# Tiles of the sparse feed forward's batch 0 issued inside the last attention batch, and a reordered head of the first phase

**Profiler page.** How to read it: one execution, slowest core, us unless ns; L and a number is a source line. 1 busy time by engine, 2 the same in 40 slices (tenths; PEclk the granted TensorE clock), 3 DMA queues, 4 the chain that set the end, 5 groups by cost and what they waited for, 6 DMA issues and landing times.

```text
span 1849.2 us, 34128 instructions
## 1 busy us (share of the span) xinstructions
PE 1733.0 (94%) x11314; PEld 1312.1 (71%) x11314; DVE 1156.4 (63%) x3577; ACT 882.6 (48%) x1556; POOL 549.6 (30%) x698
## 2 busy tenths in 40 slices
PE   5999999987999999689989999889999999999997
PEld 3566566654788878556656665578888888888886
DVE  4788788875677777778878887255333434333332
ACT  1566666663444343256656666343433333333332
POOL 2123233344233342412222223123232323323232
PEclk8799999997999999789999999789999999999999
DMA  4334333340111221322333322342131112123110
GB/s 121 82 94 106 92 97 97 85 140 24 46 36 34 68 66 35 87 76 77 91 86 88 88 77 71 114 137 76 69 116 70 70 59 69 60 69 115 59 69 12
DMA packets 106222, 144.46 MB, mean 78 GB/s; under 512 B 10969, under 2 KB 74409, under 8 KB 106025
## 3 DMA queue, kind: packets, MB, share of 16 engines
q1 hardware_dynamic: 106056, 142.37, 26.4%
HBM read 79.32 MB, written 17.04 MB: 52 GB/s over the span
## 4 chain that ended last, share of the span: by engine, by line
PE 73%; DVE 10%; issue 5%; ACT 4%; DMA 3%; SPq 2%; POOL 2%; DVEq 0%; ACTq 0%; POOLq 0%
PE f_out L1908 11%; PE f_gate L1897 10%; PE f_up L1897 10%; PE a_t L1009 9%; PE a_work L923 9%; PE a_o L1026 8%; PE a_s L997 3%; PE f_out L1491 3%; SPq L555 2%; DVE a_masked L844 2%; PE a_misc L1045 2%; PE f_gate L1458 2%; PE f_up L1458 2%; PE a_misc L1038 1%; PE f_misc L1883 1%
## 5 line engine op out<-in xcount | busy, mean ns | idle before, releaser
L844 DVE CUSTOM_DVE_ANT_0 a_masked<-a_s,key_mask 128x512 bf16<-128x512 f32 (+3 forms) x1024 | 453.5, 486 | 109.1 <-PE a_s L997 101.4
L743 ACT ACTIVATE a_probs<-a_t 128x512 f32<-128x512 f32 x640 | 359.3, 594 | 209.3 <-PE a_t L1009 205.5
L644 POOL TENSOR_SCALAR_AFFINE_SELECT a_probs<-a_probs 128x256 f32<-128x256 f32 (+1 forms) x384 | 174.3, 486 | 594.3 <-ACT a_probs L743 594.3
L997 PE MATMUL a_s<-a_k_stack,a_q_stack 64*128 64x512 f32 (+3 forms) x1024 | 307.2, 383 | 19.9 <-DMA a_k_stack<-a_pk_hi 10.1
L1703 POOL TENSOR_TENSOR f_hT_lo<-f_hidden,f_hT_hi 128x512 fp32r<-128x512 f32 x144 | 185.5, 1288 | 443.0 <-ACT f_hT_hi L1753 443.0
L1009 PE MATMUL a_t<-a_q_stack,a_k_stack 64*128 64x512 f32 (+3 forms) x1024 | 280.7, 368 | 15.1 <-issue 5.3
L1009 PEld LDWEIGHTS a_t<-a_q_stack,a_k_stack 64*128 64x128 f32 x1024 | 161.7, 192 | 173.1 <-ACT a_probs L743 89.2
L1840 DVE TENSOR_TENSOR f_silu<-f_silu,f_comb_rows 128x512 f32<-128x512 f32 x128 | 93.8, 733 | 243.2 <-ACT f_silu L1750 243.1
L1753 ACT ACTIVATE f_hT_hi<-f_hidden 128x512 fp32r<-128x512 f32 x144 | 91.1, 633 | 254.8 <-DVE f_hidden L1847 252.0
L1026 PE MATMUL a_o<-a_probs,a_v_ones 128*32 128x512 f32 (+3 forms) x2048 | 188.0, 465 | 12.4 <-POOL a_probs L644 12.4
L997 PEld LDWEIGHTS a_s<-a_k_stack,a_q_stack 64*128 64x128 f32 x1024 | 169.3, 196 | 39.9 <-DVE a_row_max L844 22.9
(11 more groups left out here) (195 smaller groups left out, 3452.6 us busy)
## 6 DMA issues: line engine op xcount, KB each, us to landing
f_comb_rows<-comb_rows SPq DMA_DIRECT2D x64, 512.0 KB, 5.4
a_q_stack<-a_pk_hi SPq DMA_DIRECT2D x128, 128.0 KB, 2.7
a_q_stack<-a_pk_lo SPq DMA_DIRECT2D x64, 128.0 KB, 2.7
a_k_stack<-a_pk_hi SPq DMA_DIRECT2D x64, 128.0 KB, 2.7
stream<-a_normed SPq DMA_DIRECT2D x16, 512.0 KB, 2.9
f_x_in<-stream SPq DMA_DIRECT2D x16, 512.0 KB, 4.8
f_x_res<-stream SPq DMA_DIRECT2D x16, 512.0 KB, 3.9
a_x_in<-_attn_hidden_states_dram SPq DMA_DIRECT2D x8, 512.0 KB, 4.0
```

Source lines behind the costliest of these rows:

```text
L644: return nc.gpsimd.affine_select(out=blocks, in_=blocks, compare_op=ALU.is_ge, fill=0.0, base=0, pattern=[[0, count], [1, P]], channel_mul ...
L743: nc.scalar.activation(probs[g % 2][:, pair, unit, :], t_bank[u % 2][:], ACT.Exp, scale=SCALE).then_inc(exp_done, 1)
L844: last = nc.vector.tensor_tensor_reduce(masked[u % 2][:, col:col + keys], s_bank[u % 2][:, col:col + keys], k.key_mask[:, S - keys:], 1.0, ...
L997: last = nc.tensor.matmul(s_bank[u % 2][:, col:col + keys], q[:, qt * P:(qt + 1) * P], key[:, 0:keys], start=i == 0, stop=True, skip_group ...
```

**Timings so far.**

| | before |
|---|---|
| time, median of 3 runs | 1848.25 us (1841.61 to 1861.11) |
| the profiled execution | 1850.93 us, span 1849.2 us |
| PE busy | 1733.0 us (94%) |
| DVE busy | 1156.4 us (63%) |
| ACT busy | 882.6 us (48%) |
| POOL busy | 549.6 us (30%) |
| chain of work that ended last | PE 73%, DVE 10%, issue 5%, ACT 4%, DMA 3%, SPq 2%, POOL 2% |

**Task.**

```python
x = L0_attn_hidden_states                                  # (8, 512, 256)
x = _layernorm(x + _L0_attn_ref(x, W_qkv, b_qkv, W_dense, b_dense))
    # 16 heads of 16, causal, softmax(q k^T * HD**-0.5) v, then dense
x = _layernorm(x + _L0_ffn_ref(x, w_gate, w_up, w_down))
    # h = silu(x @ w_gate) * (x @ w_up), width 1024
    # of each four neighbours of h keep the two largest in magnitude
    # h_sparse @ w_down
x = _layernorm(x + _L1_attn_ref(x, Wq, Wk, Wv, Wo))        # 16 query, 4 key heads
x = _layernorm(x + _L1_ffn_ref(x, gate_w, Wg, Wu, Wd, sWg, sWu, sWd))
```

**Modification.** In the head of the first attention, ScalarE and VectorE take the halves of x ahead of those of the weights. SyncE issues the query moves alone; the key moves are issued by ScalarE, behind the split of the output weights. The load of the second x stands ahead of them.

At the end of the first attention, x of the feed forward's batch 0 is turned in slots 16 to 21 (into the attention's work banks), its eight tiles are issued by TensorE in slots 24 to 41, their silu by ScalarE in slots 26 to 42, their product by VectorE in slots 27 to 42, and x of batch 1 is turned in slot 43. Slots 40 to 43 are new: they stand between the steps behind the last score. The weight splits move: high halves on GpSimd at slots 8 to 31 (before: 10 to 31, three a pair of units), low halves of set 0 on GpSimd at 15 to 18, the others on VectorE at 24 to 37 (before: all twelve on VectorE at 22 to 33). The bank order and places in memory are changed to fit. The feed forward's own batch 0 keeps only the comparison, count and mask of its first four tiles.

```diff
+HIGH_SLOTS = ((8, 10, 11, 12), (20, 21, 22, 23), (27, 28, 30, 31))
+LOW_SLOTS = ((15, 16, 17, 18), (24, 25, 26, 28), (33, 35, 36, 37))
+TILE_SLOTS = ((24, 26, 27), (27, 29, 30), (30, 32, 33), (33, 35, 36), (36, 38, 39), (39, 40, 40), (40, 41, 41), (41, 42, 42))
...
         if before is None:
             load_first_x(sp)
             load_weights(sp)
+            load_x(1)
             ones_row(sp, 0)
-            move_first(sp)
+            move_first_of(sp, "q")
         ones_row(sp, 1)
...
     def scalar_program(act):
         if before is None:
+            for step in front_steps[:HC]:
+                front_high(act, 0, 0, step)
             split_packed_high(act)
-            for step in front_steps:
+            for step in front_steps[HC:]:
                 front_high(act, 0, 0, step)
+            split_output_high(act)
+            act.wait_ge(blanked[0], 32)
+            move_first_of(act, "k")
...
         over_batches(act, body, PEELED)
+        phase.lend("scalar", SLOTS, act)
         copy_values(B - 1, NG - 1)
+        phase.lend("scalar", SLOTS + 1, act)
         for c in range(HC):
-            turn_attn(B - 1, c)
+            turn_attn(B - 1, c, last_work)
+        phase.lend("scalar", SLOTS + 2, act)
...
     def steps(n, has_prev, has_next):
-
+        if not has_prev:
+            return [("compare", 0), ("count", 0), ("mask", 0)]
...
+    def silu_tile(act, n, s, j):
+        at = n * TILES + (s * FOUR + j)
+        act.wait_ge(gate_psum, at + 1)
+        reached(act, h_done, at - 1)
+        nc.scalar.activation(silu[j % 2][:], gate_bank[j % 2][:], ACT.Silu).then_inc(silu_done, 1)
...
+    for c, (turn_at, high_at, low_at, dense_at) in enumerate(((16, 17, 17, 19), (19, 20, 20, 21))):
+        lend("tensor", turn_at, lambda pe, c=c: turn_x(pe, 0, c))
+        lend("scalar", high_at, lambda act, c=c: turn_x_high(act, 0, 0, c))
+        lend("vector", low_at, lambda dve, c=c: turn_x_low(dve, 0, 0, c))
+        lend("tensor", dense_at, lambda pe, c=c: pe.wait_ge(xT_lo, c + 1))
...
+    for i, (tile_at, silu_at, hidden_at) in enumerate(TILE_SLOTS):
+        s, j = divmod(i, FOUR)
+        lend("tensor", tile_at, lambda pe, s=s, j=j: tile(pe, 0, 0, s, j))
+        lend("scalar", silu_at, lambda act, s=s, j=j: silu_tile(act, 0, s, j))
+        lend("vector", hidden_at, lambda dve, s=s, j=j: hidden_tile(dve, 0, s, j))
+    lend("scalar", 41, lambda act: size_set(act, 0, 0))
     for c in range(HC):
-        early["tensor", 30 + c] = [lambda pe, c=c: turn_x(pe, 0, c)]
-        early["scalar", 31 + c] = [lambda act, c=c: turn_x_high(act, 0, 0, c)]
-        early["vector", 34 + c] = [lambda dve, c=c: turn_x_low(dve, 0, 0, c)]
+        lend("tensor", 43, lambda pe, c=c: turn_x(pe, 1, c))
+        lend("scalar", 42, lambda act, c=c: turn_x_high(act, 1, 1, c))
+        lend("vector", 43, lambda dve, c=c: turn_x_low(dve, 1, 1, c))
```

More of the change, by code:

```diff
@@ L429, in attention_phase @@
     o_bank, misc = bank["o"], bank["misc"]
+    last_work = t_bank if before is None else work
     w_loaded = sem("w_loaded")
@@ L580, in move_first, with move_first_of, load_x @@
             move_stack(sp, first_uses, 0, which, t)
+    def move_first_of(eng, which):
+        for t in range(4):
+            move_stack(eng, first_uses, 0, which, t)
     def sync_program(sp):
+        def load_x(n):
+            sp.wait_ge(xT_psum, n * HC)
+            sp.dma_start(x_in[:], batch_rows(x_dram, n)).then_inc(x_loaded, 16)
         if before is None:
@@ L601, in move_shift @@
                              shift[2 * a:2 * a + 2, :].bitcast(F32)).then_inc(shift_in, 16)
[L603 to L607, removed]
+        if before is not None:
+            load_x(1)
         move_shift(0, 0, 0)
@@ L723, in shift_rows, with turn_attn @@
             nc.scalar.activation(shift[:], misc[0:GH, :], ACT.Copy, scale=-1.0).then_inc(shift_row, 1)
[L725 removed]
+        def turn_attn(m, c, banks=work):
             act.wait_ge(aT_psum, m * HC + (c + 1))
[L727 removed]
+            nc.scalar.activation(aT[0][:, c, :], banks[bank_of["turn_attn", c]][:], ACT.Copy).then_inc(aT_hi, 1)
         def copy_values(m, g):
@@ L873, in dense @@
             bank = bank_of["dense", i]
-            nc.vector.tensor_tensor(norm.summed[:, two, :], work[bank][:].rearrange("p (t d) -> p t d", t=2),
+            nc.vector.tensor_tensor(norm.summed[:, two, :], banks[bank][:].rearrange("p (t d) -> p t d", t=2),
                                     x_res[:, two, :], ALU.add).then_inc(work_read[bank], 1)
@@ L908, in vector_program @@
         over_batches(dve, body, PEELED)
+        phase.lend("vector", SLOTS, dve)
         turn_out(B - 1, NG - 1)
+        phase.lend("vector", SLOTS + 1, dve)
         for c in range(HC):
-            turn_attn(B - 1, c)
+            turn_attn(B - 1, c, last_work)
+        phase.lend("vector", SLOTS + 2, dve)
         for i in range(TT // 2):
-            dense(B - 1, i)
+            dense(B - 1, i, last_work)
+        phase.lend("vector", SLOTS + 3, dve)
         for i in range(TT // 2):
@@ L928, in halves, with take @@
         return [lambda c, h=h: pick(h, c) for h in pair]
-    def take(pe, where, step):
+    def take(pe, where, step, banks=work):
         bank, before = where[step]
         reached(pe, work_read[bank], before)
-        return work[bank]
+        return banks[bank]
     def put_away(pe, where, step):
@@ L1046, in shift_turn, with turn_attn @@
             last.then_inc(shift_psum, 1)
-        def turn_attn(m, where, c):
-            bank = take(pe, where, ("turn_attn", c))
+        def turn_attn(m, where, c, banks=work):
+            bank = take(pe, where, ("turn_attn", c), banks)
             pe.wait_ge(misc_read, m * NG + 2 * (c + 1))
@@ L1053, in turn_attn, with dense @@
             last.then_inc(aT_psum, 1)
-        def dense(m, where, i):
+        def dense(m, where, i, banks=work):
             if i == 0:
@@ L1058, in dense @@
                     put_away(pe, where, ("turn_attn", c))
-            bank = take(pe, where, ("dense", i))
+            bank = take(pe, where, ("dense", i), banks)
             for t in range(2):
@@ L1125, in attention_phase @@
     signals = {"read": t_psum, "read_count": (B - 1) * SLOTS + 1, "banks": max_done, "banks_count": B * SLOTS,
-               "empty": [(exp_done, B * SLOTS), (o_copied, B * NG), (misc_read, B * NG)]}
+               "empty": [(exp_done, B * SLOTS), (o_copied, B * NG), (misc_read, B * NG)],
+               "work": [(work_read[c], last_uses["turn_attn", c][1]) for c in range(HC)],
+               "last_work": [(work_read[c], last_uses["turn_attn", c][1] + 2) for c in range(HC)]}
     phase = Phase(norm, early, signals, sync=sync_program, gpsimd=gpsimd_program, scalar=scalar_program,
@@ L1279, in split_low, with split_low_on_pool, bank_for_x, size_set @@
             last.then_inc(w_lo, 1)
+    def split_low_on_pool(pool, s, piece):
+        pool.wait_ge(w_hi, s + 1)
+        from_raw, halves = split_piece(s, piece)
+        last = nc.gpsimd.tensor_tensor(halves[1], from_raw, halves[0].bitcast(F32), ALU.subtract)
+        if piece == FOUR - 1:
+            last.then_inc(w_lo, 1)
+    def bank_for_x(m, c):
+        return up_bank[c] if isinstance(m, int) and m == 0 else turn_bank[c]
     def turn_x_high(act, m, par, c):
         act.wait_ge(xT_psum, m * HC + (c + 1))
-        nc.scalar.activation(xT[0][par][:, c, :], turn_bank[c][:], ACT.Copy).then_inc(xT_hi, 1)
+        nc.scalar.activation(xT[0][par][:, c, :], bank_for_x(m, c)[:], ACT.Copy).then_inc(xT_hi, 1)
+    def silu_tile(act, n, s, j):
[3 more added lines that the diff above has]
+        nc.scalar.activation(silu[j % 2][:], gate_bank[j % 2][:], ACT.Silu).then_inc(silu_done, 1)
+    def size_set(act, n, s):
+        act.wait_ge(h_done, n * TILES + (s * FOUR + FOUR))
+        reached(act, cmp_done, set_number(n, s))
+        nc.scalar.activation(size[:], hidden[s][:], ACT.Abs).then_inc(size_done, 1)
+    def hidden_tile(dve, n, s, j):
+        at = n * TILES + (s * FOUR + j)
+        reached(dve, lo_done, n * TILES + (s * FOUR + MASK_ORDER.index(j) + 1 - TILES))
+        dve.wait_ge(up_psum, at + 1)
+        dve.wait_ge(silu_done, at + 1)
+        nc.vector.tensor_tensor(hidden[s][:, j, :], silu[j % 2][:], up_bank[j % 2][:], ALU.mult).then_inc(h_done, 1)
     def scale_rows(act, m):
@@ L1297, in turn_x, with load_x @@
         if isinstance(m, int) and m == 0:
-            pe.wait_ge(before.signals["banks"], before.signals["banks_count"])
+            sem_of_bank, uses = before.signals["work"][c]
+            pe.wait_ge(sem_of_bank, uses - 1)
+        if isinstance(m, int) and m == 1:
+            pe.wait_ge(*before.signals["last_work"][c])
         reached(pe, xT_lo, (m - 1) * HC + (c + 1))
         for t in range(TT):
-            last = nc.tensor.transpose(turn_bank[c][:, t * P:(t + 1) * P], x_in[:, t, c * P:(c + 1) * P], k.ident[:])
```

(41 more changed lines are left out.)

80 lines of the change are left out of this document (42 added, 38 removed).

**Forecast.** It took TensorE to bound the first attention except at its two ends. Boundary 19.5 - 8 - 3 - 1 = 7.5 us plus 5.5 us in the head gave 13 us: 1835 us, 8 times in 10 between 1815 and 1850.

**Effect.** New time over old: 1.0033, so close to no change.

The changed kernel takes 1855.37 us (median of 20 runs, 1850.82 to 1865.60) against 1848.92 us (median of 20 runs, 1841.61 to 1861.11): the ratio is 1.0033, with a 95% interval of 1.0017 to 1.0050. It is 6.4 us slower, where 13 us faster was forecast, and lies above the forecast range of 1815 to 1850 us. The profiled execution took 1856.0 us, its span is 1854.3 us.

A forecast was written before the change was run, and what follows sets the result against it.

The forecast's parts named there:

- The head: Start of the first attention: the first score comes 5 to 6 us earlier, and 5.5 us reach the end.
- splitting x ahead of the weights: Head of the first attention: takes 1.2 us of VectorE out of the chain to the first score.
- The other 4 us: Head: two queues leave about six issues instead of eleven ahead of the last key landing, some 4 us less.
- The tiles in the attention: Last attention batch: batch 0's eight tiles leave 19.5 us behind the norm and cost some 8 us in their new place.
- the loads: Last attention batch: five silus between exponentials, two table loads each, 12.8 us of ScalarE, 3 us on the path.
- the hole at 430 to 435 us: Last attention batch: TensorE busy only 0.84 us of 5 behind a full GpSimd; 4 us to be won back.
- the slow clock: Last attention batch: TensorE busy 4.34 us of 5 at clock 0.50; about 4 us to be won back.
- The start of batch 1: Feed forward: batch 1 starts behind comparison and mask on VectorE, at a cost of perhaps 1 us.
- The forecast's strongest way to a slower kernel: Boundary: all 12.8 us of loads hold the exponentials, no hole fills, masks cost 8 us; about 1864 us.

**Why the prediction was wrong.**

Below, "the stretch" is the time from the end of the sixth norm scale of the first attention to the end of the first norm scale of the feed forward, in the one traced execution of each kernel: 145.5 us before, 149.8 us after.

**The main cause.** The feed forward's eight tiles of batch 0 took 19.55 us behind the attention's last norm, and putting them into the last attention batch earned nothing. The part up to batch 1's first tile grew by 12.7 us. A new wait for the masks left TensorE idle for 9.39 us, and the way from that tile to the first down product grew by 9.6 us. The work behind it took 1.6 us more, its first part at the lower clock. That is 23.9 us for 19.55, a loss of 4.3 us. Two costs of the early tiles are shown by runs: table loads between silu and exponential (with Copy in silu's place the stretch fell from 149.8 to 145.6 us) and masks with no tile beside them (with the masks earlier, 146.6 us). With both gone the stretch fell to 139.9 us, and the time from 1.0033 of the kernel before to 0.9993, level with it, at 1848.7 us; by these ratios the two costs are some 7 us.

A third cost is in what made room for the tiles. In the changed kernel the feed forward's x is turned in the banks that the attention's output product needs; with x turned behind that product the stretch was 147.1 us. That making room costs by itself is shown by the times: with all eight tiles back behind the norm the kernel took 1.0025 of the time before, and with the weight splits back in their old places too, 1.0034 (1.0017 to 1.0050), as slow as with all tiles early. The forecast had no term for this.

**The head: 5.5 us forecast, about 1 us measured, and that not clear of noise.** Of the 1.2 us from splitting x ahead of the weights 1.0 us came (the projections start at 14.77 in place of 15.80 us). The other 4 us, from moving the keys on a second queue, did not. That term was too large from the start: eleven issues less six are five, at 0.65 us each 3.3 us and not 4. The count of issues was right, five or six on the key queue in place of eleven; what was missed is that two queues do not begin together. SyncE's queue began with the queries when their projections were done; ScalarE's could only begin at 25.11 us, behind the last key projection and the split of the output weights. Before, the same first key issue began at 27.59 us, so it came 2.5 us earlier, 1.0 us of it by the earlier projections. That was given back: six key issues of the first group took 5.02 us up to the last one's start plus 3.89 us to land, against 3.25 us up to that start plus 3.16 us before, while both queues issued and moved at once. SyncE's own issues slowed too once ScalarE's stood beside them, from 0.61 to 0.65 us each to two in 2.17 us:

```profile
25.83 0.61 SPq L559 DMA_DIRECT2D a_q_stack<-a_pk_lo  x1
26.48 2.17 SPq L559 DMA_DIRECT2D a_q_stack<-a_pk_hi  x2
```

The first score starts at 34.06 us, against 34.05 us. The Trainium skill, "DMA: Bandwidth & Descriptors", "Issuing engines are not separate DMA queues", says that a second issuing engine saves only the time on the sequencer, since all run on the same 16 DMA engines. The trace agrees, and adds that this time was not saved either: issues of 0.61 us on SyncE before (27.59 to 31.45 us) became 0.74 to 1.38 us on ScalarE.

**The tiles in the attention: 8 us net plus 3 us for the loads forecast, 12.7 us measured.** This step was off by less than 2 us. The forecast counted 8 us of idle time to be filled (4 us of the hole at 430 to 435 us and 4 us elsewhere) and 4 us to be won back from the slow clock. In all 3.1 us of idle time were filled (17.7 us idle before, 14.6 us after). TensorE's busy time grew by 15.8 us for tiles that had been busy for 19.2 us, so 3.4 us came back with the clock, which rose from 0.84 to 0.93 over this part. The hole itself closed (TensorE was busy 0.84 us of 430 to 435 us before, 4.55 us after), but new waits opened in its place: for VectorE ahead of the turned x (0.60 and 1.87 us), and for exponentials behind table loads. With Copy in silu's place, and so without the loads, the part was 8.3 us longer than before, near the forecast 8 us; the table loads cost 4.2 us in that trace, and 3 were forecast.

**The start of batch 1: "perhaps 1 us" forecast, 11 us measured (9.6 us to the first down product, 1.6 us behind it).** This is the step that failed most, and that turned a gain into a loss. The comparison and mask of batch 0 were taken as a small delay of batch 1's tiles. But batch 1's tiles did not wait for them; the down product behind the second tile did. Before, four tiles of batch 0 stood on TensorE while VectorE compared and masked the other four. With all eight moved, the chain of 2.4 us of comparison, 4.0 us of count and 0.7 us of first mask on VectorE, then one high and one low half, stood alone behind the last norm, for 9.39 us. With the masks earlier the wait was 2.47 us, but the last norm came 2.4 us later behind the count, so that run gave back 3.2 us of the stretch. The forecast's strongest way to a slower kernel (about 1864 us) had 8 us for the masks, near the 9.4 us of idle time, and all 12.8 us of the loads with no hole filled, where the loads cost 4.2 us and the hole closed.

**The sum.** At the feed forward's first norm the kernel is 3.2 us behind: 1.1 us ahead from the head, 4.3 us lost at the boundary. Against the 13 us forecast the head missed by 4.4 us, the tiles by 1.7 us and the start of batch 1 by 10.2 us. The span of the profiled executions differs by 5.1 us, the medians by 6.4 us. The rest lies in work that is the same in both; runs of one kernel differ by more than that (1839.62 us at a mean clock of 0.959, 1863.65 us at 0.943).

**What stays open.** With no tile early the profiled execution is 0.5 us shorter than that of the kernel before, but the median is 5 us longer; with both costs gone it is 7.3 us shorter, and the median only level. The single traces do not stand for the medians: the traced execution of the kernel before was 2.0 us above its median, the other two were 4.0 and 5.1 us below theirs. Among the changed kernel and its variants, fall in ratio and fall in stretch agree within 3 us (both costs gone, 7 and 9.9 us; masks earlier, 3 and 3.2 us; x turned late, 4 and 2.7 us), so these prices are surer than where each kernel's stretch stands against the one before. The shared banks explain part of the loss with no tile early; whether the rest is the second turned x, the order of the banks or the places in memory is not told apart.

**What to carry to other kernels.**

Work that is moved away from a place leaves it without cover: ask which engine was hidden behind it there, here VectorE's comparison, count and mask behind four of TensorE's tiles, and leave as much as covers that. In-order queues fill idle time only where the moved piece is ready and nothing that it delays is needed soon; price it at its full length until a trace shows the hole being filled. A function of another table between exponentials cost two loads each time here, 2.6 us of ScalarE, so group such calls or leave them out of the stream. And ask what the room for the moved work costs: undo the move and keep the room, as was done here.

**What the runs showed of the hardware.**

A switch of ScalarE's tables took 1.3 us here and not more: exponentials that start at 432.00 us take 1.08 us, the load runs from 433.10 for 1.28 us, and the silu starts at 434.39 us. The Trainium skill, "ScalarE: Activation LUTs", "What ACT_TABLE_LOAD costs", gives about 1283 ns for the load, which the trace bears out, and another 1380 ns for a drain, 2.66 us together. In this stream the drain is not seen, and the measurement decides.

GpSimd slowed beside VectorE's weight splits. With all eight tiles back behind the norm, three triangular selects took 3.59 us while VectorE split weights, and 1.36 us elsewhere. GpSimd, in order of time:

```profile
430.46 3.59 POOL L655 TENSOR_SCALAR_AFFINE_SELECT a_probs<-a_probs 128x512 f32<-128x512 f32 x3 [6.64 <-ACT a_probs L759]
434.02 1.01 POOL L221 TENSOR_TENSOR a_ln_rstd<-a_ln_var_eps,neg_half 128x4 f32<-128x4 f32 x1
...
443.25 1.36 POOL L655 TENSOR_SCALAR_AFFINE_SELECT a_probs<-a_probs 128x512 f32<-128x512 f32 x3 [4.40 <-ACT a_probs L759]
```

and VectorE:

```profile
429.35 1.06 DVE L1316 TENSOR_TENSOR f_gate_lo<-f_raw_gate,f_gate_hi 128x512 fp32r<-128x512 f32 x1
430.34 1.05 DVE L1316 TENSOR_TENSOR f_up_lo<-f_raw_up,f_up_hi 128x512 fp32r<-128x512 f32 x1
431.31 1.42 DVE L1316 TENSOR_TENSOR f_gate_lo<-f_raw_gate,f_gate_hi 128x512 fp32r<-128x512 f32 x1
432.64 1.19 DVE L1316 TENSOR_TENSOR f_up_lo<-f_raw_up,f_up_hi 128x512 fp32r<-128x512 f32 x1
```

The Trainium skill, "SBUF — State Buffer", "Who interferes with whom", says that a VectorE instruction with two inputs in SBUF contends with a GpSimd instruction that reads SBUF. These rows agree: the splits have two such inputs. Of the three that ran beside the triangles the last two took 1.42 and 1.19 us; the first took 1.05 us, as the one ahead of the triangles did (1.06 us).
